# AdaLN block with attention and eight experts: first half reordered, routing exponentials moved to ScalarE, gate and up of experts 1 and 2 as three products

## The chip, the cores and the metric

One Trainium2 chip, all eight cores, each running the same program on its own 256 of the 2048 tokens. No core waits for another. The metric is device time in microseconds of the slowest core, the median over executions. The profile shows one execution; its span runs from the first to the last instruction of a core.

## The reference

`x` is 2 x 1024 x 128. Six modulation vectors come from `silu(c) @ wmod`. What follows is a layer norm, a small attention over segments of four tokens, a residual, a second layer norm, and a mixture of eight experts in which every token goes through every expert with weights from two softmaxes.

```
mod = (_silu(L0_c) @ L0_wmod).reshape(L0_c.shape[0], 6, 1, -1)
sa, ca, ga, sb, cb, gb = ...
h = _layernorm(x) * (1 + ca) + sa
x = x + ga * _L0_attn_ref(h, ...)
h = _layernorm(x) * (1 + cb) + sb
x = x + gb * _L0_ffn_ref(h, ...)

# _L0_ffn_ref
router_probs = softmax(x @ w_router)
gate_weights = softmax(x @ w_gating / 0.1)
g, u = x @ w_gate[e], x @ w_up[e]            # 128 x 512 for each of 8 experts
expert_out = (silu(g) * u) @ w_down[e]
cw = router_probs * gate_weights ; cw = cw / (sum(cw) + 1e-9)
out = sum over e of expert_out[e] * cw[e]
```

## The kernel before

Everything is written by hand, with semaphores; the order on each engine is the order in which its block is written. A core holds its 256 tokens as two tiles of 128 (`TILES`), and features lie on partitions in the expert stage, so that a moving operand has 256 columns.

**SyncE** issues all loads on one queue: `x`, then `mod_a` (weights of the first shift and scale), `attn_qk`, `attn_v`; it then waits for `attn_qk` to land, and issues `late` and the eight experts (`w_raw[:, e]`, 768 KB each, L260).

**First half** (TensorE L477 to L573). `mod_a` gives shift and scale; the normalised tokens are transposed (`xT`), scaled to `hT` by ScalarE (L348), and go through q and k (L508, L509), products on VectorE, scores (L522), an exponential on ScalarE (L361, `s_exp`), values (L531) weighted by the probabilities (`pv`, L644 on VectorE), the transposed attention output `oT` (TensorE L551, bias added by ScalarE L370), and the projection (L556). Statistics, `rstd` on GpSimd (L270), and two transposes then give `h2`, the moving operand of all experts. Between these steps stand matmuls on a zero tile, `warm(...)` (L407), whose numbers are in `WARM`; nothing reads what they write.

**Second half.** A loop over `PAIRS` = 16 pairs; two pairs make an expert, a pair is two chunks of 128 hidden features. For each pair TensorE makes gate (`g_ps`) and up (`u_ps`), ScalarE silu (L339), VectorE the product `act_f` (L691), and TensorE the down product three pairs later (`LAG` = 3). Gate and up come in two forms. `exact` (L424) multiplies fp32 by fp32. `three` (L429 to L431) splits the weights and `h2` into a high and a low fp32r part and sums three products, lo x hi, hi x hi and hi x lo. The high part `w_hi` is made by ScalarE (L332), the low part `w_lo` by GpSimd (L247), one half expert (128 x 512) per instruction. `FIRST_SPLIT` = 3 says that experts 0, 1 and 2 use `exact` and 3 to 7 use `three`. `HI_AT` says after which pair's silu ScalarE makes which `w_hi`; GpSimd makes all ten `w_lo` in a row once `cw_ready` and `h2_lo_ready` are there. The routing weights are made on VectorE from logits (L465, behind the first gate product): the two softmaxes' exponentials are a polynomial of order 6 there (`route_args`, `route_exp`), spread over pairs 0 to 2. ScalarE needs one table for exp and another for silu, and loads the second at L362, behind `s_exp`.

TensorE waits ahead of a pair's gate for the silu of two pairs before (one of two PSUM banks), ahead of its up for that pair's `act_f`.

## Time and profile before

| | us |
|---|---|
| median of 3 runs | 68.19 (67.09 to 68.30) |
| profiled execution, slowest core | 67.47 |
| its span on the slowest core (core 2) | 65.3 |
| spans of cores 0 to 7 | 64.4, 64.2, 65.3, 63.8, 64.3, 64.8, 64.2, 64.8 |
| TensorE busy, share of the span | 92% |
| VectorE, ScalarE, GpSimd | 48%, 39%, 33% |

The profiled execution's own time is 2.2 us longer than its span. The page also divides the span in 40 slices of 1.63 us; TensorE is at nine tenths or more in nearly all, and the transfers run from slice 1 to slice 17. Times in the rows further down are microseconds from the span's start of the core that is named.

### The profile page before, as it was taken

The numbers are of one execution on the slowest core, as the hardware profiler recorded it, in microseconds if no ns is written. First come the engines' busy times: TensorE is split into PE (matmuls) and PEld (weight loads), VectorE is DVE, ScalarE is ACT, GpSimd is POOL, SyncE is SP. The second block draws the span as 40 slices with busy tenths as digits, with TensorE's granted clock in tenths as the row PEclk, the third lists the DMA queues.
The fourth block names the chain that finished last, engine by engine and source line by source line (L and its number), as shares of the span: only waits on it lengthen the run. The fifth ranks groups of instructions, "written<-read, shape, count | busy, mean of one in ns | idle before, by whom it ended". The sixth has DMA issues, their size and how long they took to land.

```text
span 65.3 us, 1078 instructions; the slowest of 8 cores (63.8 to 65.3 us)
## 1 busy us (share of the span) xinstructions
PE 60.3 (92%) x378; PEld 54.6 (84%) x378; DVE 31.2 (48%) x93; ACT 25.7 (39%) x52; POOL 21.9 (33%) x40
## 2 busy tenths in 40 slices
PE   3979978999998999999999999999999999999950
PEld 3959957999795888888878898989999999999940
DVE  1057217381164188786046424540890953548540
ACT  5210164290435248660097365666463123303000
POOL 4437924606031000006999926436720000000000
PEclk9999999999999999999999999999999999999999
DMA  0934999998999999950000000000000000000002
GB/s 0 189 75 140 188 185 245 260 354 222 290 346 352 309 339 380 342 219 4 0 0 10 0 0 0 0 0 5 0 0 0 0 0 10 0 0 0 0 0 80
DMA packets 2165, 7.42 MB, mean 114 GB/s; under 512 B 240, under 2 KB 1008, under 8 KB 2160
## 3 DMA queue, kind: packets, MB, share of 16 engines
q1 hardware_dynamic: 2016, 7.29, 37.9%
q10 hardware_dynamic: 144, 0.07, 0.4%
q8 instruction: 3, 0.05, 0.3%
q14 instruction: 2, 0.02, 0.1%
HBM read 7.22 MB, written 0.13 MB: 113 GB/s over the span
## 4 chain that ended last, share of the span: by engine, by line
PE 81%; DMA 5%; ACT 3%; DVE 3%; issue 1%; POOL 1%; SPq 1%; DVEq 0%; ACTq 0%
PE e L424 20%; PE g L424 8%; PE u L424 8%; DMA mod_a_sb<-mod_a 5%; PE g L430 4%; PE g L429 4%; PE u L430 4%; PE u L431 4%; PE u L429 4%; PE g L431 4%; PE m L407 3%; PE m L417 3%; PE m L585 3%; PE m L522 2%; PE g L551 2%; PE g L491 2%
## 5 line engine op out<-in xcount | busy, mean ns | idle before, releaser
L247 POOL TENSOR_TENSOR w_lo<-w_raw,w_hi 128x512 fp32r<-128x512 f32 x10 | 12.8, 1301 | 15.1 <-DVE h_lo L791 10.1
L691 DVE TENSOR_TENSOR act_f<-silu_g,u 128x512 f32<-128x512 f32 x16 | 11.0, 686 | 14.4 <-PE u L431 10.4
L339 ACT ACTIVATE silu_g<-g 128x512 f32<-128x512 f32 x16 | 9.5, 594 | 14.5 <-PE g L431 11.3
L424 PE MATMUL e<-act_f,w_raw 128*128 128x256 f32 x56 | 14.6, 386 | 0.0
L424 PEld LDWEIGHTS e<-act_f,w_raw 128*128 128x128 f32 x56 | 9.8, 189 | 1.4
L407 PE MATMUL m<-idle 128*128 128x128 f32 x42 | 7.9, 347 | 1.1 <-DVE idle L716 1.1
L407 PEld LDWEIGHTS m<-idle 128*128 128x128 f32 x42 | 7.2, 258 | 1.1 <-DVE idle L716 1.1
L429 PE MATMUL g<-h_hi,w_lo 128*128 128x256 f32 x20 | 7.5, 373 | 0.0
L424 PE MATMUL g<-h,w_raw 128*128 128x256 f32 x24 | 6.3, 383 | 0.2 <-ACT h L379 0.2
L424 PE MATMUL u<-h,w_raw 128*128 128x256 f32 x24 | 6.2, 382 | 0.0
L332 ACT ACTIVATE w_hi<-w_raw 128x512 fp32r<-128x512 f32 x10 | 6.2, 621 | 0.0
L430 PE MATMUL g<-h_hi,w_hi 128*128 128x256 f32 x20 | 5.6, 279 | 0.0
L431 PE MATMUL g<-h_lo,w_hi 128*128 128x256 f32 x20 | 5.6, 278 | 0.0
L424 PEld LDWEIGHTS g<-h,w_raw 128*128 128x128 f32 x24 | 4.4, 190 | 0.9 <-ACT h L379 0.4
L424 PEld LDWEIGHTS u<-h,w_raw 128*128 128x128 f32 x24 | 4.5, 190 | 0.6
L698 DVE SCALAR_TENSOR_TENSOR part<-e,gates,cwB 128x256 f32<-128x256 f32 x7 | 3.4, 480 | 2.5 <-PE e L424 2.2
L430 PE MATMUL u<-h_hi,w_hi 128*128 128x256 f32 x16 | 4.5, 279 | 0.0
L429 PE MATMUL u<-h_hi,w_lo 128*128 128x256 f32 x16 | 4.5, 278 | 0.0
L431 PE MATMUL u<-h_lo,w_hi 128*128 128x256 f32 x16 | 4.5, 278 | 0.0
L429 PEld LDWEIGHTS g<-h_hi,w_lo 128*128 128x128 f32 x20 | 3.8, 189 | 0.3
L430 PEld LDWEIGHTS g<-h_hi,w_hi 128*128 128x128 f32 x20 | 3.8, 189 | 0.3
L431 PEld LDWEIGHTS g<-h_lo,w_hi 128*128 128x128 f32 x20 | 3.8, 188 | 0.0
(153 smaller groups left out, 89.8 us busy)
## 6 DMA issues: line engine op xcount, KB each, us to landing
w_raw<-experts SPq DMA_DIRECT2D x8, 768.0 KB, 14.6
late_sb<-late SPq DMA_DIRECT2D x1, 264.0 KB, 3.5
attn_qk_sb<-attn_qk SPq DMA_DIRECT2D x1, 192.0 KB, 3.9
attn_v_sb<-attn_v SPq DMA_DIRECT2D x1, 192.0 KB, 3.9
x<-xs SPq DMA_DIRECT2D x1, 132.0 KB, 2.5
mod_a_sb<-mod_a SPq DMA_DIRECT2D x1, 128.0 KB, 3.6
out_t<-acc SPq DMA_DIRECT2D x1, 64.0 KB, 1.6
out_t<-acc ACTq DMA_DIRECT2D x1, 64.0 KB, 1.6
```

Source lines behind the costliest of these rows:

```text
L247: eng.tensor_tensor(w_lo[:, e, m, :], w_raw[:, e + FIRST_SPLIT, m, :], w_hi[:, e, m, :].bitcast(F32), ALU.subtract).then_inc(w_lo_done, 1)
L332: act.activation(w_hi[:, e, m, :], w_raw[:, e + FIRST_SPLIT, m, :], ACT.Copy).then_inc(w_hi_done, 1)
L339: act.activation(silu_g[:, p % 2, :], g_ps[p % 2][:, :], ACT.Silu).then_inc(silu_done, 1)
L407: pe.matmul(bank[:, 0:P], idle[:, :], idle[:, :], start=True, stop=True)
L417: last = pe.matmul(last_ps[t], w_raw[:, E - 1, 2, tile(first + c)], act_f[:, p % RING, c * N + t * P:c * N + (t + 1) * P], start=p == IN_P ...
L424: return pe.matmul(out, w_raw[:, e, m, tile(chunk)], moving, start=first, stop=end)
L429: pe.matmul(out, w_lo[:, e - FIRST_SPLIT, m, tile(chunk)], hi[:, :], start=True, stop=False)
L430: pe.matmul(out, w_hi[:, e - FIRST_SPLIT, m, tile(chunk)], hi[:, :], start=False, stop=False)
L431: return pe.matmul(out, w_hi[:, e - FIRST_SPLIT, m, tile(chunk)], lo[:, :], start=False, stop=True)
L585: last = pe.matmul(m_ps[(i + 1) % 2][:, c * N:(c + 1) * N], pick_r[:, 2 * i + c, :], cwT[:, :], start=True, stop=True)
L691: dve.tensor_tensor(act_f[:, p % RING, :], silu_g[:, p % 2, :], u_ps[p % 2][:, :], ALU.mult).then_inc(act_done, 1)
L698: dve.scalar_tensor_tensor(out=part[:, e % 2, :], in0=e_ps[e % 2][:, 0:N], scalar=gates[:, GB:GB + 1], in1=cwB[:, e, :], op0=ALU.mult, op1 ...
```

## The change

Loads: `attn_qk` is issued ahead of `mod_a`, and SyncE waits for it before `attn_v`, not behind it.

First half: tile 1 of `hT` and of `oT` goes from ScalarE to VectorE. The product for the value bias moves ahead of `v_w`'s. The three products of the late modulation (`mod_b_ps`) move from ahead of the output weights to behind the projection. `WARM` becomes start 8 (7), mod 1 (3), probs gone (3), x1 1 (4).

Split: `FIRST_SPLIT` = 1, so experts 1 and 2 use `three` as well, and there are 14 half experts to split, not 10. ScalarE makes the first two `w_hi` around `out_wT` and the third behind `x1`; GpSimd makes the first two `w_lo` ahead of the second `rstd`.

Routing: logits go ahead of the first gate product. VectorE only makes the peak and a shift from it; ScalarE takes four exponentials (128 x 8 each) straight from PSUM, and loads silu's table behind them, where it had done so behind `s_exp`. `h2_hi`, `h2_lo` and the weights (`route_weights`) come ahead of pair 0.

```diff
-FIRST_SPLIT = 3
-HI_AT = {0: 1, 1: 2, 2: 3, 3: 4, 4: 5, 5: 6, 6: 7, 7: 8, 8: 9, 9: 10}
-WARM = {"start": 7, "mod": 3, "k": 1, "probs": 3, "x1": 4, "x2": 3, "h2": 2}
+FIRST_SPLIT = 1
+HI_AT = {0: 4, 1: 5, 2: 6, 3: 7, 4: 8, 5: 9, 6: 10, 7: 11, 8: 12, 9: 13, 10: 14}
+WARM = {"start": 8, "mod": 1, "k": 1, "x1": 1, "x2": 3, "h2": 2}
...
             sp.dma_start(x[:, :], xs).then_inc(x_in, 16)
+            sp.dma_start(attn_qk_sb[:, :], attn_qk).then_inc(attn_qk_in, 16)
             sp.dma_start(mod_a_sb[:, :], mod_a).then_inc(mod_a_in, 16)
-            sp.dma_start(attn_qk_sb[:, :], attn_qk).then_inc(attn_qk_in, 16)
+            sp.wait_ge(attn_qk_in, 16)
             sp.dma_start(attn_v_sb[:, :], attn_v).then_inc(attn_v_in, 16)
-            sp.wait_ge(attn_qk_in, 16)
             sp.dma_start(late_sb[:, :], late).then_inc(late_in, 16)
...
+            for i in range(2):
+                split_low(pool, i)
+            rstd_of(1)
             pool.wait_ge(mod_b_raw, 1)
...
-            rstd_of(1)
...
             act.activation(s_exp[:, :], s_arg[:, :], ACT.Exp, scale=1.0 / math.sqrt(HD)).then_inc(exp_done, 1)
-            act.preload_act_table(ACT.Silu)
+            split_to(1)
             act.wait_ge(out_w_up, 1)
             act.activation(out_wT[:, :], out_w_ps[:, 0:D], ACT.Copy).then_inc(out_w_ready, 1)
+            split_to(2)
...
+            act.wait_ge(r_shifted, 1)
+            for a in range(GROUPS):
+                act.activation(e_out[:, a * E:(a + 1) * E], logits_ps[:, a * E:(a + 1) * E], ACT.Exp, scale=(1.0, 1.0 / GATE_TEMP)[a % 2],
+                               bias=r_shift[:, a:a + 1]).then_inc(r_exp_done, 1)
+            act.preload_act_table(ACT.Silu)
             for p in range(PAIRS):
```

How the rows move on three engines follows. ScalarE before, from the attention's exponential (`s_exp`) to the first silu:

```order
L361 ACTIVATE s_exp<-s_arg 128x48
L362 ACT_TABLE_LOAD
L364 ACTIVATE out_wT<-u 128x128
L367 ACTIVATE raw_mods<-u 128x3
L370 ACTIVATE oT<-g,b_v 128x128 x2
L373 ACTIVATE x<-e 128x128 x2
L376 ACTIVATE xn<-xn,rstd 128x128
L379 ACTIVATE h<-g,raw_mods,cb_one 128x128
L339 ACTIVATE silu_g<-g 128x512
```

And the same stretch in the changed kernel, where `w_hi` is a half expert's high part and `h_hi` that of `h2`:

```order
L355 ACTIVATE s_exp<-s_arg 128x48
L326 ACTIVATE w_hi<-w_raw 128x512
L358 ACTIVATE out_wT<-u 128x128
L326 ACTIVATE w_hi<-w_raw 128x512
L362 ACTIVATE oT<-g,b_v 128x128
L365 ACTIVATE x<-e 128x128 x2
L326 ACTIVATE w_hi<-w_raw 128x512
...
L377 ACTIVATE h_hi<-h 128x256
L380 ACTIVATE e_out<-m,r_shift 128x8 x4
L382 ACT_TABLE_LOAD
L333 ACTIVATE silu_g<-g 128x512
```

Three `w_hi` now stand among the first half's copies, one of them ahead of `out_wT`, and the table load stands right ahead of the first silu.

GpSimd before, from the diagonal of the attention gate (`ga_diag`) on; the second `rstd` is the one of the second layer norm:

```order
L312 TENSOR_TENSOR ga_diag<-ident,gates 128x128
L314 TENSOR_SCALAR cb_one<-raw_mods 128x1
...
L287 TENSOR_TENSOR gates<-gate_abs,gate_sign 128x1
L270 TENSOR_TENSOR rstd<-var_eps,minus_half 128x2
L247 TENSOR_TENSOR w_lo<-w_raw,w_hi 128x512 x10
```

The same in the changed kernel:

```order
L304 TENSOR_TENSOR ga_diag<-ident,gates 128x128
L237 TENSOR_TENSOR w_lo<-w_raw,w_hi 128x512 x2
L260 TENSOR_TENSOR rstd<-var_eps,minus_half 128x2
L309 TENSOR_SCALAR cb_one<-raw_mods 128x1
...
L237 TENSOR_TENSOR w_lo<-w_raw,w_hi 128x512 x12
```

Two `w_lo` have come ahead of that `rstd`, and twelve are left for the expert stage.

TensorE before, from the values (`m<-a_qkv,hT`) to the transposes of `x1`; rows with `idle` are the warm matmuls:

```order
L531 MATMUL m<-a_qkv,hT 128x128 x4
L536 MATMUL u<-c_silu,late_sb 128x128 x3
L540 MATMUL u<-ga_diag,late_sb 128x128
...
L407 MATMUL m<-idle 128x128 x3
L551 MATMUL g<-ident,pv 128x128 x6
L556 MATMUL e<-out_wT,oT 128x128 x2
L407 MATMUL m<-idle 128x128 x4
L561 MATMUL e<-ident,x 128x128 x2
```

The same in the changed kernel:

```order
L532 MATMUL m<-a_qkv,hT 128x128 x4
L537 MATMUL u<-ga_diag,late_sb 128x128
...
L546 MATMUL g<-ident,pv 128x128 x6
L551 MATMUL e<-out_wT,oT 128x128 x2
L555 MATMUL u<-c_silu,late_sb 128x128 x3
L406 MATMUL m<-idle 128x128
L560 MATMUL e<-ident,x 128x128 x2
```

The late modulation's three products have gone behind the projection, and the warm matmuls ahead of `pv`'s products are gone.

## Rows read from the trace of the kernel before

**Rows 1.** Chain that ended last, core 2: start, us, engine, tile, line.

```profile
19.09 0.74 POOL rstd L270
...
21.31 1.13 PE g L424 x4
...
29.79 0.86 PE g L424 x4
...
31.52 0.86 PE e L424 x4
...
35.82 0.12 PE g L429
...
37.24 0.43 PE m L585 x2
```

**Rows 2.** Busy time by stretch, core 2: stretch, us, PE, PEld, DVE, ACT, POOL, PEclk, DMA.

```profile
21.31:62.95 41.64, 41.60 (x254) 37.36 (x254) 22.20 (x58) 17.99 (x33) 12.82 (x10) 1.00 0.17 62
...
62.95:65.00 2.05, 0.00 (x0) 0.00 (x0) 0.35 (x1) 0.00 (x0) 0.00 (x0) 1.00 0.22 64
65.00:65.30 0.30, 0.00 (x0) 0.00 (x0) 0.00 (x0) 0.00 (x0) 0.00 (x0) 0.75 0.00 0
```

**Rows 3.** SyncE's issues with landings: experts 1, 2 on core 4; 1 on core 2.

```profile
6.75 0.43 SPq L260 DMA_DIRECT2D w_raw<-experts  x1
...
DMA to landing us min/median/max: 9.9/9.9/9.9
...
7.23 0.43 SPq L260 DMA_DIRECT2D w_raw<-experts  x1
...
DMA to landing us min/median/max: 12.1/12.1/12.1
...
6.42 0.43 SPq L260 DMA_DIRECT2D w_raw<-experts  x1
...
DMA to landing us min/median/max: 8.8/8.8/8.8
```

**Rows 4.** Timeline of core 4: start, us, engine, line, operation, count, idle before.

```profile
11.75 0.24 ACT L361 ACTIVATE s_exp<-s_arg 128x48 f32<-128x48 f32 x1
12.01 1.28 ACT L362 ACT_TABLE_LOAD   x1
12.80 1.02 DVE L644 TENSOR_TENSOR pv<-m,probs 128x384 f32<-128x384 f32 x2
...
13.32 0.28 ACT L364 ACTIVATE out_wT<-u 128x128 f32<-128x128 f32 x1
...
14.68 1.50 PE L551 MATMUL g<-ident,pv 128*128 128x128 f32 x12
...
15.55 0.37 ACT L370 ACTIVATE oT<-g,b_v 128x128 f32<-128x128 f32 x1 [1.89 <-PE g L551]
16.06 1.07 PE L556 MATMUL e<-out_wT,oT 128*128 128x128 f32 x4
```

**Rows 5.** The page's costliest groups: line, engine, busy, mean ns, idle before.

```profile
L247 POOL TENSOR_TENSOR w_lo<-w_raw,w_hi 128x512 fp32r<-128x512 f32 x10 | 12.8, 1301 | 15.1 <-DVE h_lo L791 10.1
...
L339 ACT ACTIVATE silu_g<-g 128x512 f32<-128x512 f32 x16 | 9.5, 594 | 14.5 <-PE g L431 11.3
...
L332 ACT ACTIVATE w_hi<-w_raw 128x512 fp32r<-128x512 f32 x10 | 6.2, 621 | 0.0
```

**Rows 6.** The page's issues of the first loads, median us to landing.

```profile
attn_qk_sb<-attn_qk SPq DMA_DIRECT2D x1, 192.0 KB, 3.9
...
mod_a_sb<-mod_a SPq DMA_DIRECT2D x1, 128.0 KB, 3.6
```

**Rows 7.** Timeline of the warm matmuls: core 2, twice, then core 3.

```profile
1.10 3.35 PE L407 MATMUL m<-idle 128*128 128x128 f32 x14 [1.10 <-DVE idle L716]
...
5.91 1.41 PE L407 MATMUL m<-idle 128*128 128x128 f32 x6
...
4.87 0.83 PE L407 MATMUL m<-idle 128*128 128x128 f32 x6
```

More of the change, by code:

```diff
@@ L315, in _ @@
             gate(GB).then_inc(gb_ready, 1)
-            rstd_of(1)
             pool.wait_ge(cw_ready, 1)
             pool.wait_ge(h2_lo_ready, 1)
-            for i in range(2 * (E - FIRST_SPLIT)):
+            for i in range(2, 2 * (E - FIRST_SPLIT)):
                 split_low(pool, i)
@@ L345, in _ @@
             act.wait_ge(mod_a_ready, 1)
-            for t in range(TILES):
-                act.wait_ge(xT_up, t + 1)
-                act.activation(hT[:, tile(t)], xT_ps[t][:, 0:P], ACT.Identity, scale=mods[:, CA:CA + 1], bias=mods[:, SA:SA + 1]).then_inc(h_ready, 1)
+            act.wait_ge(xT_up, 1)
+            act.activation(hT[:, tile(0)], xT_ps[0][:, 0:P], ACT.Identity, scale=mods[:, CA:CA + 1], bias=mods[:, SA:SA + 1]).then_inc(h_by_act, 1)
             act.activation(hT[:, N:N + STEP], xT_ps[0][:, 0:STEP], ACT.Identity, scale=mods[:, CA:CA + 1], bias=mods[:, SA:SA + 1]).then_inc(h_wrapped, 1)
@@ L361, in _ @@
             act.activation(s_exp[:, :], s_arg[:, :], ACT.Exp, scale=1.0 / math.sqrt(HD)).then_inc(exp_done, 1)
-            act.preload_act_table(ACT.Silu)
+            split_to(1)
             act.wait_ge(out_w_up, 1)
             act.activation(out_wT[:, :], out_w_ps[:, 0:D], ACT.Copy).then_inc(out_w_ready, 1)
+            split_to(2)
             act.wait_ge(b_v_ready, 1)
-            act.wait_ge(mod_b_up, 1)
-            act.activation(raw_mods[:, GB:CB + 1], mod_b_ps[:, 0:3 * P:P], ACT.Copy).then_inc(mod_b_raw, 1)
-            for t in range(TILES):
-                act.wait_ge(oT_up, t + 1)
-                act.activation(oT[:, tile(t)], oT_ps[t][:, 0:P], ACT.Identity, bias=b_v[:, :]).then_inc(oT_ready, 1)
+            act.wait_ge(oT_up, 1)
+            act.activation(oT[:, tile(0)], oT_ps[0][:, 0:P], ACT.Identity, bias=b_v[:, :]).then_inc(oT_by_act, 1)
             for t in range(TILES):
@@ L459, in up @@
                     pe.wait_ge(silu_done, p - 1)
-                for c in range(2):
-                    last = exact(g_ps[p % 2][:, c * N:(c + 1) * N], e, 0, first + c, h2[:, :], True, True)
-                last.then_inc(g_up, 1)
                 if p == 0:
@@ L466, in up @@
                     last.then_inc(logits_up, 1)
+                for c in range(2):
+                    last = exact(g_ps[p % 2][:, c * N:(c + 1) * N], e, 0, first + c, h2[:, :], True, True)
+                last.then_inc(g_up, 1)
                 if p >= 2:
@@ L504, in _ @@
             last.then_inc(bias_up, 1)
[L506 removed]
+            pe.wait_ge(h_by_act, 1)
+            pe.wait_ge(h_by_dve, 1)
             pe.wait_ge(a_qk_ready, 1)
@@ L513, in _ @@
             pe.matmul(ga_ps[:, 2 * P:3 * P], ga_w, c_silu[:, :].to_broadcast([P, P]), start=True, stop=True).then_inc(ga_up, 1)
+            pe.matmul(bias_v_ps[:, 3 * P:4 * P], in_wT_v, col(V_B).to_broadcast([P, P]), start=True, stop=True).then_inc(bias_v_up, 1)
             pe.matmul(joint_ps[:, 2 * D:3 * D], v_w, in_wT_v, start=True, stop=True).then_inc(a_v_up, 1)
@@ L523, in _ @@
             last.then_inc(scores_up, 1)
-            pe.wait_ge(ga_raw, 1)
-            pe.matmul(bias_v_ps[:, 3 * P:4 * P], in_wT_v, col(V_B).to_broadcast([P, P]), start=True, stop=True).then_inc(bias_v_up, 1)
             pe.wait_ge(a_v_ready, 1)
@@ L532, in _ @@
             last.then_inc(v_up, 1)
+            pe.wait_ge(gate_ready, 1)
             pe.wait_ge(late_in, 16)
-            for slot, i in enumerate((GB, SB, CB)):
-                last = pe.matmul(wide(mod_b_ps, slot), late_w[i], c_silu[:, :].to_broadcast([P, P]), start=True, stop=True)
-            last.then_inc(mod_b_up, 1)
-            pe.wait_ge(gate_ready, 1)
             pe.matmul(out_w_ps[:, 0:D], out_w, ga_diag[:, :], start=True, stop=True).then_inc(out_w_up, 1)
@@ L543, in _ @@
                 pe.matmul(proj_ps[t][:, 0:D], out_b_rep[:, :], ga_diag[:, :], start=False, stop=False)
-            pe.wait_ge(arg_ready, 1)
-            warm(WARM["probs"], score_ps)
             pe.wait_ge(b_v_ready, 1)
@@ L554, in _ @@
             for t in range(TILES):
-                pe.wait_ge(oT_ready, t + 1)
+                pe.wait_ge((oT_by_act, oT_by_dve)[t], 1)
                 pe.matmul(proj_ps[t][:, 0:D], oT[:, tile(t)], out_wT[:, :], start=False, stop=True).then_inc(proj_up, 1)
+            pe.wait_ge(arg_ready, 1)
+            for slot, i in enumerate((GB, SB, CB)):
+                last = pe.matmul(wide(mod_b_ps, slot), late_w[i], c_silu[:, :].to_broadcast([P, P]), start=True, stop=True)
+            last.then_inc(mod_b_up, 1)
             warm(WARM["x1"], score_ps)
@@ L772, in _ @@
             dve.tensor_copy(acc[:, :], x1T_ps).then_inc(acc_set, 1)
-            route_args()
+            route_shift()
+            dve.wait_ge(h2_hi_ready, 1)
+            dve.tensor_tensor(h2_lo[:, :], h2[:, :], h2_hi[:, :].bitcast(F32), ALU.subtract).then_inc(h2_lo_ready, 1)
+            route_weights()
             for p in range(PAIRS):
```

79 lines of the change are left out of this document (29 added, 50 removed).

## The prediction

> **What bounds the kernel now.** I read the chain of waits first, on core 2, the slowest. From 21.31 us, where the first gate product starts, it is TensorE alone [rows 1]. The table by stretch says the same: between 21.31 and 62.95 TensorE is busy for 41.60 of 41.64 us [rows 2]. So the expert stage is a sum of matmuls. I call its start T. From T to the end of the span core 2 takes 65.3 - 21.31 = 44.0 us, and that is all product time and a short tail. Whatever the first half does moves T; whatever the split does shortens the 44.0.
>
> Ahead of T the chain hops between engines (one of its steps is GpSimd's `rstd` at 19.09, 0.74 us long [rows 1]), so I went to the timeline, and to the loads. The loads matter because the change lets the first half wait for the second expert's weights, which nothing in the first half reads before. So the third view is SyncE's queue with its landings, on the cores where they are late. On core 4 expert 1 is issued at 6.75 and lands 9.9 us later, at 16.65; expert 2 at 7.23 + 12.1 = 19.3 [rows 3].
>
> **The split.** A pair's gate and up as `exact` go from 29.79 to 31.52, 1.73 us; as `three` from 35.82 to 37.24, 1.42 us [rows 1]. Four pairs change form: 4 x (1.73 - 1.42) = **1.25 us off** the stage. This is the surest term, since TensorE has no idle time there. Twelve `w_lo` in the stage at 1.30 us are 15.6 us of GpSimd's time, and 14 `w_hi` at 0.62 are 8.7 us of ScalarE's [rows 5]; over 42 us both fit.
>
> **Start of the expert stage.** Logits only change places with the first gate product, 0. But silu now has a chain ahead of it: logits (about 0.5 us from T), peak and shift (about 0.5 with the waits between), four exponentials at not more than the 0.24 us of `s_exp` [rows 4] (near 0.9), the table load 1.28 [rows 4], silu 0.59 [rows 5]. The first silu ends at T + 3.8. TensorE needs it for the third pair's gate, behind logits and two exact pairs, 0.5 + 2 x 1.73 = T + 4.0. It just fits; the product of the first `act_f` behind it is needed at T + 4.7 and comes at T + 4.5. I take **+0.1** for this, between 0 (all fits) and 0.6 (exponentials as slow as three of `s_exp`'s steps each).
>
> How long a table load takes needs a second look, as a switch of tables now lies where it can be seen. In the row it is 1.28 us, from 12.01 to 13.29, and `out_wT` starts at 13.32 [rows 4], so nothing follows the load. The Trainium skill, ScalarE: Activation LUTs, What ACT_TABLE_LOAD costs, puts a drain of about 1.38 us on top of a load of 1.283 us. The trace agrees with the load and shows no drain behind it. By the page's figure (an estimate) the first silu would end near T + 5.2 and TensorE would lose about 1.3 us rather than 0.1.
>
> **The first half, by engine alone.** Without waits for experts it would get shorter. Gone from ahead of `pv`'s products are three late products and three warm ones (12 passes near 0.11 us, 1.3 us), and one bias product. That is why the products of `pv`, which ran from 14.68 to about 16.05 on core 4 with their operand ready from about 13.3 [rows 4], can end near 14.4. The parallel `hT` and `oT` tiles are worth some tenths more. Against this, `mod_a` now lands behind `attn_qk`: 1.5 to 1.7 us from 3.6 and 3.9 us to landing [rows 6] means a landing near 5.2 to 5.5, about 0.5 later than core 2 has it, which the two warm matmuls fewer (0.9 us of the six passes' 1.41 [rows 7]) pay for.
>
> **The first half, with its new waits.** ScalarE now has `w_hi` of expert 1 ahead of `out_wT` and of `oT`. `s_exp` ends at 11.99 on core 4; expert 1 lands at 16.65 [rows 3, 4]. ScalarE stands for over 4 us, with `out_wT` and `oT` queued behind. Do the loads come earlier in the changed kernel? SyncE is released earlier (by about 1.1 us, as `attn_qk` is second in the queue), but has `attn_v`, 192 KB in 1.5 KB rows, to send behind that point, about another 1.1 us. I take no shift; bounds are 1.0 us earlier and 0.5 later.
>
> From the landing L = 16.65 on the slowest such core:
>
> - ScalarE: `w_hi` 0.62, `out_wT` 0.28, `w_hi` 0.62, `oT` 0.37 [rows 4, 5]: the projection starts at L + 1.95 = 18.6. Before, it started at 16.06 there [rows 4].
> - GpSimd: behind the first `w_hi` two `w_lo` of 1.30, so it is free for `rstd` at L + 0.65 + 2.6 = L + 3.3. `var_eps` is there at about the same time (projection 0.5, statistics 0.9 behind L + 1.95).
> - `rstd` 0.74, and from its end (19.83) to T before it took 21.31 - 19.83 = 1.5 us [rows 1].
>
> T = 16.65 + 3.3 + 0.74 + 1.5 = **22.2**. The third `w_hi` waits for expert 2 (19.3), ends at 19.95, and is within this. The slowest core before had T = 21.31, so this is **+0.9** on the maximum (core 2, whose experts I did not put late, gains; core 4 becomes the slowest).
>
> **The clock behind the wait.** With `pv`'s products done at 14.4 and the projection at 18.6, TensorE has nothing to do for 4.2 us on core 4; the warm matmuls that filled this place are out. What the profile has on such an idle time is the end of the span: last matmul at 62.95, granted clock 1.00 until 65.00 and 0.75 as a mean over 65.00 to 65.30, so it fell about 2.2 us into the idleness [rows 2]. A mean of 0.75 is part at 2.4 GHz, part at 1.2. At the start, where the engine comes from rest, a warm pass takes 3.35 / 14 = 0.24 us, and on core 3 0.83 us for six a little later, 0.14 with the overlap [rows 7]. So passes cost double until the clock is up, which took from 1.10 to before 4.87 on core 3 (I take 3.4 us) and beyond 5.91 on core 2, near 6.0 us [rows 7]. Half of this time is lost if TensorE is the bound in it: 1.7 to 3.0 us. I take **+1.7**, the low end, since part of the time lies where it waits for others.
>
> The Trainium skill, TensorE: Matmul & The Clock Gate, HAM oscillation, says that a long wait for a DMA between bursts of matmuls brings the clock down, and the next burst starts cold. It speaks against this change, and the rows at the end of the span agree. By it the lost time is paid, without it the sum is lower by the whole term.
>
> **The sum**, on the profiled execution's own time: 67.47 + 0.9 (T) - 1.25 (split) + 0.1 (first silu) + 1.7 (clock) = **68.9 us**. The median of the runs shown is 68.19, 0.7 above that execution; I leave my sum on the profiled one.
>
> **Rivals.**
>
> A, the forecast: the wait for expert 1, and the clock falls on a late core. 68.9, own range 68.2 to 69.8. Chance 0.43.
>
> B: the same wait, but TensorE keeps its clock, as it did in every pause before the last product. 68.9 - 1.7 = 67.2. For it: the fall was seen only behind the last matmul. Against: 4.2 us is longer than the 2.2 after which it fell. 0.23.
>
> C, the other side: the experts land earlier, because SyncE is released earlier and `attn_v` costs the queue nothing. At 1.4 us earlier L is 15.25, T = 20.8, the idle time 2.8 us with luck on the clock: 67.47 + (20.8 - 21.31) - 1.25 + 0.1 = 65.8. It decides from L below 15.6 on all eight cores: T = 21.1 and 66.1. For it: on core 2 expert 1 landed at 6.42 + 8.8 = 15.2 [rows 3]. Against: it has to be so on every core, and core 4 was 1.4 us later in the same execution. 0.22.
>
> D: more is lost: the clock comes back only inside the expert stage, where TensorE never waits, and takes as long as on core 2 at the start: 3.0 rather than 1.7, 70.2. 0.12.
>
> **How the numbers follow.** Leaving out the far half of D and the near edge of C, the range is 65.9 to 70.4. About 2% is what a measurement of this kernel can tell from no change. C gives faster (0.22). B and the lower half of A are within 2%: 0.23 + 0.20 = 0.43. The upper half of A and D are slower: 0.35. The point is A's.
>
> **What would show it.** Right: on the slowest core ScalarE's `w_hi` idles on the load of `w_raw` for 2 us or more ahead of `out_wT`; TensorE's idle time ahead of the projection; GpSimd's two `w_lo` end directly ahead of `rstd`; a granted clock below 1 between about 17 and 25 us on cores whose experts land late; split pairs of 1.42 us from the third on; first silu ending 3.8 us behind T. Wrong: expert 1 there before `s_exp` ends, a clock of 1.00 everywhere (B or C), or TensorE idle ahead of the third pair's gate.

## The result and the profile after

Over 15 executions of each, interleaved, the kernel before has a median of 67.25 us (66.79 to 68.56), the changed one 68.99 us (67.43 to 73.87). The ratio is 1.0098, with a 95% interval of 1.0061 to 1.0135: the changed kernel is about 1% slower. The ratio leaves out the slower executions of both kernels, among them seven of the changed kernel in which neighbouring cores ran at a lower clock (71.4 to 73.9 us; the kernel before has none above 68.6), and the experiments come back to those.

The profiled execution took 67.74 us; its cores (span, mean granted clock of TensorE):

```profile
core 0: 65.6 us, clock 0.974
...
core 5: 63.0 us, clock 1.000
core 6: 65.7 us, clock 0.974
...
```

Before, the spans were 63.8 to 65.3 us. Now the best core is 0.8 us faster than the best before, and two cores, those whose clock is not 1, are 0.3 and 0.4 us slower than the slowest before. The kernel's time is that of the slowest.

Core 6 is one of the two. Its timeline on ScalarE, TensorE and GpSimd (start, us, engine, line, operation, idle time before with its releaser), which answers to [rows 4]:

```profile
11.36 0.24 ACT L355 ACTIVATE s_exp<-s_arg 128x48 f32<-128x48 f32 x1 [1.79 <-DVE s_arg L629]
15.92 0.63 ACT L326 ACTIVATE w_hi<-w_raw 128x512 fp32r<-128x512 f32 x1 [4.31 <-DMA w_raw<-experts]
16.45 0.26 ACT L358 ACTIVATE out_wT<-u 128x128 f32<-128x128 f32 x1
16.61 0.62 ACT L326 ACTIVATE w_hi<-w_raw 128x512 fp32r<-128x512 f32 x1
17.13 0.36 ACT L362 ACTIVATE oT<-g,b_v 128x128 f32<-128x128 f32 x1
...
16.62 2.50 POOL L237 TENSOR_TENSOR w_lo<-w_raw,w_hi 128x512 fp32r<-128x512 f32 x2 [5.14 <-ACT w_hi L326]
19.36 0.73 POOL L260 TENSOR_TENSOR rstd<-var_eps,minus_half 128x2 f32<-128x2 f32 x1 [0.24 <-DVE var_eps L620]
...
13.30 1.39 PE L546 MATMUL g<-ident,pv 128*128 128x128 f32 x11
17.64 0.89 PE L551 MATMUL e<-out_wT,oT 128*128 128x128 f32 x4 [2.95 <-ACT oT L362]
...
22.56 0.62 PE L461 MATMUL m<-late_sb,h 128*128 128x16 f32 x4 [0.16 <-ACT h L374]
```

ScalarE waits 4.31 us for expert 1. `out_wT` and `oT` stand behind it, TensorE is idle for 2.95 us ahead of the projection, and GpSimd's two low parts end just ahead of `rstd`. The expert stage begins, with the logits, at T = 22.56. The page gives the same as a share: of the chain that ended last, 15% is the transfer of `w_raw`.

What the clock made of it, core 6 by stretch (us, PE, PEld, DVE, ACT, POOL, PEclk, DMA, GB/s):

```profile
14.80:17.60 2.80, 0.00 (x0) 0.00 (x0) 0.35 (x1) 1.57 (x4) 0.97 (x1) 1.00 0.95 301
17.60:19.00 1.40, 1.36 (x8) 1.40 (x9) 0.73 (x4) 0.38 (x2) 1.40 (x2) 0.63 1.00 320
...
20.00:21.00 1.00, 1.00 (x7) 1.00 (x6) 0.29 (x1) 0.42 (x2) 0.82 (x5) 0.50 1.10 375
21.00:22.00 1.00, 1.00 (x9) 1.00 (x9) 0.02 (x1) 0.00 (x0) 0.55 (x3) 0.81 0.91 326
...
22.56:63.31 40.75, 40.71 (x270) 37.42 (x270) 21.42 (x46) 20.33 (x39) 15.24 (x12) 1.00 0.13 47
```

No matmul between 14.80 and 17.60 with the clock still at 1.00; it falls with the first products behind the wait and is 0.50 (1.2 GHz) from about 18.0 to 21.4. It is whole again ahead of T, so the expert stage does not pay for it. The last row answers to [rows 2]: from T to the last matmul 40.75 us, where core 2 before had 41.64, so 0.89 us less. The tail behind it is as before, 2.4 us.

The new routing, core 6, ScalarE:

```profile
23.64 0.74 ACT L380 ACTIVATE e_out<-m,r_shift 128x8 f32<-128x8 f32 x4 [0.62 <-DVE r_shift L653]
24.40 1.28 ACT L382 ACT_TABLE_LOAD   x1
25.69 0.60 ACT L333 ACTIVATE silu_g<-g 128x512 f32<-128x512 f32 x1
```

The first silu ends at 26.29 = T + 3.73, and follows the table load after 0.01 us. TensorE does not stop behind it.

**One number ties all cores.** The spread of T is the spread of L, the landing of expert 1. On the six cores whose clock held, L is 14.35 to 16.23 us and T - L is 5.57 or 5.58 us on every one. Core 3, where the load lands at 16.23:

```profile
16.26 0.63 ACT L326 ACTIVATE w_hi<-w_raw 128x512 fp32r<-128x512 f32 x1 [2.66 <-DMA w_raw<-experts]
21.81 0.62 PE L461 MATMUL m<-late_sb,h 128*128 128x16 f32 x4 [0.16 <-ACT h L374]
```

On cores 0 and 6 T - L is 6.28 and 6.66: the clock costs 0.70 and 1.08 us there.

### The profile page after: what moved, and what is told of

Its sections match the earlier page's. It is cut to its first block, busy times and chain, and to the rows that moved or that the text cites. A ratio compares the mean times of both kernels' runs of the same rounds, so it can differ in the third digit from the quotient of the medians.

```text
span 65.7 us, 1091 instructions; the slowest of 8 cores (63.0 to 65.7 us)
## 1 busy us (share of the span) xinstructions
PE 58.2 (89%) x380; PEld 53.7 (82%) x380; DVE 30.6 (47%) x83; ACT 27.6 (42%) x58; POOL 26.9 (41%) x46
## 4 chain that ended last, share of the span: by engine, by line
PE 69%; DMA 20%; SPq 2%; ACT 2%; issue 2%; DVE 1%; ACTq 0%
PE e L423 20%; DMA w_raw<-experts 15%; DMA attn_qk_sb<-attn_qk 5%; PE g L428 5%; PE g L430 5%; PE u L428 5%; PE u L429 5%; PE g L429 5%; PE u L430 5%; PE g L423 3%; PE m L416 3%; PE u L423 3%; PE m L584 3%; PE m L406 2%; PE u L555 2%
## 5 line engine op out<-in xcount | busy, mean ns | idle before, releaser
L237 POOL TENSOR_TENSOR w_lo<-w_raw,w_hi 128x512 fp32r<-128x512 f32 x14 | 17.7, 1284 | 18.3 <-ACT w_hi L326 14.0
L326 ACT ACTIVATE w_hi<-w_raw 128x512 fp32r<-128x512 f32 x14 | 8.7, 624 | 4.3 <-DMA w_raw<-experts 4.3
L428 PE MATMUL g<-h_hi,w_lo 128*128 128x256 f32 x28 | 10.2, 364 | 0.0
L430 PE MATMUL g<-h_lo,w_hi 128*128 128x256 f32 x28 | 7.9, 282 | 0.0
L429 PE MATMUL g<-h_hi,w_hi 128*128 128x256 f32 x28 | 7.9, 281 | 0.0
L428 PE MATMUL u<-h_hi,w_lo 128*128 128x256 f32 x24 | 6.8, 282 | 0.0
L690 DVE TENSOR_TENSOR acc<-acc,part 128x256 f32<-128x256 f32 x7 | 4.6, 656 | 0.2
L429 PEld LDWEIGHTS u<-h_hi,w_hi 128*128 128x128 f32 x24 | 4.5, 188 | 0.0
L428 PEld LDWEIGHTS u<-h_hi,w_lo 128*128 128x128 f32 x24 | 4.5, 188 | 0.0
L430 PEld LDWEIGHTS u<-h_lo,w_hi 128*128 128x128 f32 x24 | 4.5, 188 | 0.0
```

What stands on the lines that cost most here:

```text
L237: eng.tensor_tensor(w_lo[:, e, m, :], w_raw[:, e + FIRST_SPLIT, m, :], w_hi[:, e, m, :].bitcast(F32), ALU.subtract).then_inc(w_lo_done, 1)
L326: act.activation(w_hi[:, e, m, :], w_raw[:, e + FIRST_SPLIT, m, :], ACT.Copy).then_inc(w_hi_done, 1)
L428: pe.matmul(out, w_lo[:, e - FIRST_SPLIT, m, tile(chunk)], hi[:, :], start=True, stop=False)
L429: pe.matmul(out, w_hi[:, e - FIRST_SPLIT, m, tile(chunk)], hi[:, :], start=False, stop=False)
L430: return pe.matmul(out, w_hi[:, e - FIRST_SPLIT, m, tile(chunk)], lo[:, :], start=False, stop=True)
L690: dve.tensor_tensor(acc[:, :], acc[:, :], part[:, e % 2, :], ALU.add).then_inc(acc_done, 1)
```

## The experiments

T of each core below is the start of the first product that reads `h2`, L the landing of expert 1's load. "At 0.81" is a granted clock of 13/16 of full speed. Experiments of one group ran on one chip with the kernel before beside them; a ratio is to that kernel, with its 95% interval.

### First group: which part of the change costs what (before: 67.3 us)

**Late split.** The early high and low parts move behind the first half.

```diff
-            split_to(1)                      # ScalarE, ahead of out_wT
-            split_to(2)                      # ahead of oT
-            split_to(3)                      # behind x1
+            split_to(1)                      # behind x1
+            split_to(2)                      # behind h2_hi
-            for i in range(2): split_low(pool, i)   # ahead of rstd_of(1)
+            for i in range(2): split_low(pool, i)   # behind gate(GB)
```

> The changed kernel with the early splits taken out of the first half: the first w_hi goes behind the copies of x1, the second ahead of the routing exponentials, and GpSimd makes the first two w_lo behind the gate of the experts, so neither out_wT nor the second rstd waits for expert 1. Theory (the wait for the second expert's load is what the change lost): T, the start of the expert stage, falls from 22.5 us on the slowest core to about 19.8, with 43.1 us behind it as in the changed kernel: span near 62.9, time near 65.0, ratio to before 0.965, and a granted clock of 1.00 in the first half. Rival (the first half is no shorter by engine alone, since mod_a lands later and warm matmuls were all that left): T near 21.3, ratio 0.99.

**Fill.** Ten warm matmuls between `pv`'s products and the projection (`+ warm(10, score_ps)`).

> The changed kernel with ten more warm matmuls (20 passes, 2.2 us) on TensorE between the products of pv and the projection, where it waits for the load. Theory (the clock falls because of the idle time and costs about 1 us on the late cores): the clock stays at 1.00 on all cores, T on a core whose expert 1 lands at 16.2 is 21.7 rather than 22.5, ratio 0.995 to 1.00. Rival (the clock falls for another reason or costs nothing): ratio 1.01 as the changed kernel, or above, as the warm matmuls are themselves in the way.

**Load order.** `attn_qk` behind `mod_a` again, SyncE's wait behind `attn_v`.

> The changed kernel with the loads issued in the order of before: mod_a, attn_qk, attn_v, then the wait for attn_qk. Theory (expert 1 lands when it did before, the new order only moved 192 KB behind the wait): landing of expert 1 within 0.5 us, T and ratio within 0.5% of the changed kernel, 1.01. Rival (the new order is what gets the experts in earlier): landings 0.5 to 1 us later, ratio 1.02.

**No early split.** `FIRST_SPLIT = 3`, before's `HI_AT`, no early high or low parts; the rest of the change stays.

> The changed kernel with the split undone: experts 0 to 2 exact as before, no w_hi or w_lo in the first half; the reordered first half, the loads and the routing on ScalarE stay. Theory: T near 19.8 as nothing waits for expert 1, and 41.64 + 0.2 us of products behind it, with 2.35 us of tail: span near 64.0, ratio 0.98. Rival (the first half is no shorter by engine alone): T near 21.3, ratio 1.00 to 1.005.

Measured, medians: 71.4, 72.2, 71.7 and 72.3 us. None of the forecasts of a gain came true on the kernel's time, and one thing is behind all four: in 21 of 23 executions one to three pairs of neighbouring cores (0 and 1, 2 and 3, ...) went to 0.81 about 5 to 6 us behind T and stayed there (spans of 68 to 72 us). The cores that did not fall still answer the question:

- Without the early parts T is 18.9 to 19.9 us on seven of eight cores (late split), and those of them that did not fall have spans of 62.3 to 63.0 us. The wait for expert 1 is worth up to 3 us of T on a late core: with the load landing at 16.74 us T is 19.58 there (T - L = 2.84, not 5.57).
- The eighth core, at T = 21.16, has no wait for an expert: its clock rose only at 10.5 us. The old load order shows why. Core 3 of the changed kernel, then core 3 with the old order of loads:

```profile
5.80 1.20 PE L490 MATMUL g<-c_silu,mod_a_sb 128*128 128x128 f32 x4 [0.91 <-DMA mod_a_sb<-mod_a]
...
8.50 0.93 PE L502 MATMUL m<-x,attn_qk_sb 128*128 128x128 f32 x4
```

```profile
4.68 0.99 PE L490 MATMUL g<-c_silu,mod_a_sb 128*128 128x128 f32 x4
...
6.38 0.61 PE L502 MATMUL m<-x,attn_qk_sb 128*128 128x128 f32 x4
```

`mod_a` lands behind `attn_qk`, TensorE stops for 0.91 us in its warm-up, and the same four products take 0.93 instead of 0.61 us: passes cost double until 9.2 us there. In the old order the clock was up by 7 us on all eight cores.

- The fill did keep the clock: no core at half speed behind the wait. But on core 6 the matmuls ran to 18.9 where `oT` was ready at 17.3, so they stood in the way. With the late rise of the clock beside it (up at 9.4 to 10.2 us on four cores) T was 20.7 to 22.9. On core 1, whose clock was up at 4.6 us, they had ended ahead of `oT`, and T - L is 5.58.
- The old load order left two cores at half clock from 18.0 to 21.4 us, as the changed kernel has it, and no core without the early parts has this fall: it belongs to them. Expert 1 landed at 16.32 us at the latest (16.23 in the changed kernel), so the new order does not bring it in earlier. The two executions without a pair at 0.81 (68.0 and 68.1 us) give 1.012 [1.008, 1.016], as its theory said.

### Second group: GpSimd beside the loads (before: 69.5 us)

The rival then was that GpSimd's low parts, earlier in all four kernels, bring the pairs down.

**Low parts behind the loads** (`+ pool.wait_ge(w_in[E - 1], 16)` in the kernel without early split), and the same **with the old load order**; the kernel before **with early low parts** (its waits for `cw_ready` and `h2_lo_ready` gone); and the **first half only** (no early split, routing on VectorE as before).

> The version without the early splits (experts 0 to 2 exact), in which two to six cores had a granted clock of 0.81 from about 5 us behind T on, with one wait more: GpSimd starts its w_lo only when the last expert has landed, near 30 us, as it did by itself in the kernel before (29.9). Theory G (the lower clock comes when GpSimd's splits run beside TensorE, ScalarE and the loads): granted clock 1.00 on all cores, span 64.0 on most cores, time near 66.5, ratio 0.985. Rival F (the lower clock comes from something in the reordered first half or from the routing on ScalarE): unchanged, 71 to 73 us with two or more cores at a mean clock near 0.88.

> The first of these kernels (w_lo behind the last expert's landing) with the loads in the order of before too. Theory L (attn_qk first delays mod_a to 5.5 us and more, TensorE idles ahead of it, and on some cores its passes halve their time only at 9 to 10 us, which puts T 1.5 us later there): no core has T above 20.0, where core 3 had 21.1; slowest span near 63.6, time 65.8, ratio 0.978 if the clock stays. Rival: T of the slowest core stays at 21.

> The kernel before with one thing changed: GpSimd does not wait for cw_ready and h2_lo_ready ahead of its first w_lo, so that it starts near 24 us and not at 29.9, beside the loads. Nothing on TensorE waits for it sooner, so the chain is the same. Theory G: pairs of cores get a mean clock near 0.88 and the time is 71 to 73 us. Rival F: 67.3 us, ratio 1.00, clock 1.00.

> The version without the early splits and with the routing of before as well (polynomial on VectorE over pairs 0 to 2, silu's table behind s_exp, logits behind the first gate product): what is left of the change is the first half's order, its warm matmuls and the loads. GpSimd's w_lo starts near T + 8.6, about 28 us, when cw_ready comes. Theory G: clock 1.00 nearly everywhere, span 63.5 to 65 depending on when the clock rises, time 66.5, ratio 0.985 to 0.99. Rival F (the first half makes the clock fall): 71 to 73 us.

Medians 70.1, 68.4, 70.7 and 69.4 us. This chip could not decide it: here the kernel before itself goes to 0.81 for part of the expert stage on all cores (mean clock 0.92 to 0.96 on cores 4 to 7, 0.985 on the others), and the four did so too (the third on cores 4 to 7 alone in four of its six executions). One execution of 323 us is left aside. Three things can be read. The second has T at 18.6 to 19.5 us on all eight cores, as its theory said: with the old order the clock rises early everywhere. It is faster than all executions of before in all of its nine but one (67.6 to 68.6, one 70.3, against 69.2 to 71.0). The third is 1.2 us slower in the median, but its times overlap with those of before (69.9 to 71.3).

### Third group: which of the two waits (before: 67.3 us)

**Low parts behind rstd.** Only GpSimd's two low parts move, behind `gate(GB)`. **High parts behind x1.** Only ScalarE's `split_to(1)` and `split_to(2)` go, so that `split_to(3)` makes all three behind `x1`. **Late split with the old load order** joins the two edits of the first group. **Low parts behind the loads, again**, with the old load order.

> The changed kernel, where only GpSimd's first two low parts move behind the second rstd; ScalarE's first high parts stay where they were. Theory (ScalarE's wait carries it): oT still stands behind the first high part, the projection starts at the landing L of expert 1 plus 1.95, statistics are ready at L + 3.4, as late as GpSimd was free before. T changes by at most 0.2 us on the cores where L is 15.5 us or later, and the granted clock still falls there. Rival (GpSimd's two low parts of 1.25 us each ahead of rstd are the wait): T 0.6 us or more earlier there.

> The changed kernel, where only ScalarE's first two high parts move behind the first residual x1, so that out_wT and oT no longer stand behind a load; GpSimd's first two low parts stay ahead of rstd. Theory (there are two waits, each enough by itself): the projection starts near 15 us on all cores, but low parts need high parts, high parts need expert 1, and rstd stands behind two low parts: L + 0.65 + 2.5, then rstd. On cores with L of 15.5 us or later T stays at L + 5.4 to L + 6.6, within 0.3 us of the changed kernel at the same L, and TensorE's idle time of 2.5 us or more now lies behind the transposes of x1. Rival (ScalarE's wait alone carries it): T 1 us or more earlier on those cores.

> The changed kernel with two things undone: the first high parts and low parts of the weights behind the first half (as in the late-split experiment), and attn_qk behind mod_a again, SyncE's wait behind attn_v. Theory (wait plus loads): no step of the first half waits for an expert, and mod_a lands by 5 us on every core, so that the granted clock is up before 7.5 us on every core and T is 18.8 to 19.8 us on all eight, none at 21.1. From T to the end of the span 43.1 us where the clock holds: spans 61.9 to 62.9, time 64.1 to 65.1 us, a ratio near 0.96, the fastest of all kernels. Rival (neighbouring cores fall to a granted clock of 0.81 whenever their expert stages start early and together): the spans of the pairs that fall are 68 to 70, time 71 us or more, in more than half of the executions. Second rival (the clock's late rise has nothing to do with mod_a's landing): one core or more still at T above 20.8.

> The same kernel as in the experiment with the low parts behind the last load and the loads in the old order (three exact experts, no early high or low parts), a second time, on whatever chip this call has, beside the late split in the old order of loads. Theory (without the waits and with the clock up early, T is 18.8 to 19.8 us, the expert stage is that of before, 44.0 us): spans 62.8 to 63.8, ratio to before near 0.98 where before's clock is 1.00. Theory G (GpSimd's low parts beside loads, TensorE and ScalarE bring the clock of a pair of cores down): no core at 0.81 here, against some in the late split. Rival (the fall to 0.81 does not depend on where GpSimd's low parts lie): pairs at 0.81 here as often as there, time 71 us or more.

The first: T - L is 5.51 or 5.52 on the four cores whose clock held and whose expert 1 came behind 14 us, 6.58 to 6.67 on the three at half clock, against 5.57 and 6.28 to 6.66. ScalarE's wait carries it, GpSimd's place costs 0.06 us, as its theory said. Its time, 73.0 us (71.9 to 74.9 in four executions), is that of pairs at 0.81.

The second did worse than either theory said, and took 72.6 us (1.080 [1.075, 1.085]). Core 4:

```profile
15.47 1.06 PE L549 MATMUL e<-out_wT,oT 128*128 128x128 f32 x4
...
21.47 0.47 PE L563 MATMUL m<-ident,xn 128*128 128x128 f32 x1 [3.13 <-DVE xn L752]
...
17.78 2.49 POOL L237 TENSOR_TENSOR w_lo<-w_raw,w_hi 128x512 fp32r<-128x512 f32 x2 [5.47 <-ACT w_hi L326]
```

```profile
21.00:24.00 3.00, 2.53 (x11) 2.48 (x12) 1.26 (x4) 1.26 (x3) 1.15 (x6) 0.50 1.00 297
24.00:27.50 3.50, 3.50 (x9) 2.78 (x9) 1.95 (x13) 3.14 (x7) 0.81 (x1) 0.50 0.97 325
```

The projection starts at 15.47, without a wait. But the low parts now need high parts made behind `x1`, and `rstd` stands behind both. TensorE is idle for 3.13 us ahead of the last transposes (T is 22.81), and the clock is at 0.50 from 21 to 27.5 us, most of it inside the expert stage, and about as long on seven of eight cores: spans 66.9 to 70.8. On the two cores with L above 15.5 T - L is 6.31 and 6.61, as its first theory said; on the other six the landing no longer sets T (7.0 to 10.6). This is what rival D of the prediction describes, made by moving the same wait.

The third has T at 18.6 to 19.2 on all eight cores, as its first theory said; the mechanism of the first half is closed with it. And all eight cores went to 0.81 in three of four executions (70.7 us, 1.051 [1.045, 1.057]), as the rival said. The fourth clears GpSimd, on this chip. Core 5, which fell, by stretch (columns as above):

```profile
22.00:24.50 2.50, 2.50 (x13) 2.18 (x12) 1.67 (x6) 2.49 (x6) 0.00 (x0) 1.00 1.00 324
24.50:28.00 3.50, 3.50 (x16) 2.95 (x15) 1.59 (x3) 2.15 (x5) 0.00 (x0) 0.82 0.98 345
```

```profile
29.35 4.95 POOL L237 TENSOR_TENSOR w_lo<-w_raw,w_hi 128x512 fp32r<-128x512 f32 x4 [10.01 <-DMA w_raw<-experts]
```

The clock is at 0.82 from 24.5 us, GpSimd's first low part starts at 29.35. Low parts are not needed for the fall.

### Fourth group: first half or routing (before: 67.15 us, 13 executions)

**First half only, old load order.** The changed kernel's first half with before's routing, table load, split and order of loads. **Later start**: the fourth kernel of the third group with `WARM["h2"]` 9 instead of 2. **Expert 2 split**: the kernel before with `FIRST_SPLIT = 2`, `HI_AT` up to 12, GpSimd's two waits gone, and `h2_lo` ahead of the routing weights on VectorE. **Routing only**: the kernel before with logits ahead of the first gate, the exponentials and silu's table on ScalarE, `h2_hi`, `h2_lo` and the weights ahead of pair 0.

> The changed kernel's first half alone, in before's order of loads: routing polynomial on VectorE, silu's table behind s_exp, three exact experts, no early high or low parts. TensorE's first half is the early one, T 18.8 to 19.8 us. Theory T (a pair of neighbouring cores falls to a granted clock of 0.81 some 5 us behind T when both start the expert stage early and close together): pairs fall here too, in more than half of the executions, spans 68 to 70 there, time 71 us or more. Rival R (the routing on ScalarE, with what it lets start early on GpSimd and VectorE, brings the fall): no core at 0.81, T to the end 44.0 us, spans 62.8 to 63.8, time 65.0 to 66.0 us, ratio 0.975.

> The kernel with the low parts behind the last load, before's order of loads, three exact experts and routing on ScalarE, with seven more warm matmuls (14 passes of 0.11 us) between the last transposes and the logits: T moves by 1.5 us, from 18.8 to 19.8 us to 20.3 to 21.3 us, where before has it; nothing else is changed. Theory T (early start decides): no core at 0.81, time 66.5 to 67.5 us, the same as before within 1%. Rival R (routing on ScalarE decides), and the rival that the first half's emptier TensorE decides: pairs at 0.81 as without the delay, time 72 us or more.

> The kernel before, with gate and up of expert 2 alone as three products, its high parts made behind the first two silus and GpSimd's low parts without the waits for the routing weights and h2_lo, so about 6 us earlier; first half and routing as before. The split gives 2 x 0.30 = 0.6 us less from T to the end (43.4 instead of 44.0), T unchanged: time 0.6 us under before, ratio 0.991. Theory G (low parts beside the loads bring the clock of pairs down): cores at 0.81 in some executions, time 72 us there. Rivals T and R: none at 0.81.

> The kernel before with the routing of the changed one alone: logits ahead of the first gate, exponentials and silu's table on ScalarE ahead of the first silu, h2_hi, h2_lo and the weights ahead of pair 0; loads, first half and the three exact experts as before. T 19.8 to 21.3 us as before, less about 0.1 from the logits' place. First silu ends at T + 3.75, no stall of TensorE ahead of the third pair: time within 0.3 us of before, ratio 1.000 to 1.005. Theory T: no pair at 0.81 or only rarely. Rival R: pairs at 0.81 in more than half of the executions, time 71 us or more.

Measured: 65.72 us (0.980 [0.971, 0.988]); 66.85 (0.997 [0.994, 1.000]); 68.00 (1.012 [1.008, 1.017]); 73.53 (1.096 [1.090, 1.101]). Core 2 has a span of 63.3 us and a mean clock of 1.000 in the first, 70.6 us and 0.881 in the last.

**Added to the kernel before, the new routing brings the fall (in five executions of five); the early first half does not**, with T at 18.5 to 19.6 us and no core at 0.81 in four. That is against theory T. But rival R does not hold as it was written either: the later start has the same routing, and none of its cores fell in ten executions. The expert 2 split, with low parts from 23.5 us on beside the loads, had no core at 0.81 in four. ScalarE in the routing-only kernel with two stretches of it (columns as above), then ScalarE in the kernel before, core 2 of each:

```profile
21.87 1.28 ACT L377 ACT_TABLE_LOAD   x1
23.16 0.60 ACT L330 ACTIVATE silu_g<-g 128x512 f32<-128x512 f32 x1
23.66 0.62 ACT L323 ACTIVATE w_hi<-w_raw 128x512 fp32r<-128x512 f32 x1
24.18 0.59 ACT L330 ACTIVATE silu_g<-g 128x512 f32<-128x512 f32 x1
...
```

```profile
23.00:26.00 3.00, 3.00 (x15) 2.62 (x14) 1.78 (x6) 2.99 (x7) 1.55 (x2) 0.98 1.07 336
26.00:29.00 3.00, 3.00 (x13) 2.54 (x12) 1.35 (x2) 1.41 (x3) 2.98 (x3) 0.81 0.61 220
```

```profile
22.48 0.60 ACT L339 ACTIVATE silu_g<-g 128x512 f32<-128x512 f32 x1 [1.22 <-PE g L424]
22.97 0.62 ACT L332 ACTIVATE w_hi<-w_raw 128x512 fp32r<-128x512 f32 x1
24.65 0.60 ACT L339 ACTIVATE silu_g<-g 128x512 f32<-128x512 f32 x1 [1.06 <-PE g L424]
```

Silu waits for its table until T + 3.1 and then catches up: ScalarE is busy for 2.99 of 3 us, beside TensorE, VectorE and transfers at their full rate, and behind this the clock goes to 0.81. Before, a silu and a high part come every 1.7 us or so. That the crowding is the cause would be an inference from these rows, and others speak against it. The later start on core 2, then core 2 of the kernel without early split, in the very execution in which six other cores fell:

```profile
23.00:26.00 3.00, 3.00 (x15) 2.62 (x14) 1.79 (x6) 2.99 (x7) 0.00 (x0) 1.00 1.01 351
```

```profile
22.50:25.50 3.00, 3.00 (x16) 2.62 (x14) 1.83 (x5) 3.00 (x6) 1.75 (x2) 1.00 0.98 317
25.50:28.50 3.00, 3.00 (x15) 2.66 (x14) 1.14 (x2) 1.21 (x3) 3.00 (x3) 1.00 0.91 328
```

The same three full microseconds of ScalarE, and a clock of 1.00. So the crowding does not suffice. Between the routing-only kernel and the later start lie the first half, the seven warm matmuls ahead of T and GpSimd's low parts behind the loads; which of them keeps the clock is not shown. (The later start's T lies only 0.9 us behind that of the kernel without it, in the third group, not 1.5.)

The expert 2 split was to gain 0.6 us and lost 0.8. Core 1:

```profile
30.83 0.39 PE L427 MATMUL g<-h_hi,w_lo 128*128 128x256 f32 x1 [0.88 <-DVE h_lo L787]
...
23.46 1.27 POOL L247 TENSOR_TENSOR w_lo<-w_raw,w_hi 128x512 fp32r<-128x512 f32 x1 [3.86 <-ACT w_hi L330]
...
23.58 1.20 DVE L658 TENSOR_TENSOR e_frac<-e_arg,e_int 128x32 f32<-128x32 f32 x1
```

`e_frac` takes 1.20 us, 0.19 on core 2 of the kernel before, and ends at 24.78, just behind GpSimd's low part (24.73). So VectorE's polynomial was held up again and again, `h_lo` came late, and TensorE stood for 0.88 us of the 1.4 us that are missing. The Trainium skill, SBUF — State Buffer, Who interferes with whom, says that a VectorE instruction with two SBUF inputs contends with a GpSimd one that reads SBUF, and the one that comes second waits until the other is done; the rows agree. `act_f`, whose one input is in PSUM, stayed at 0.68 us. In the changed kernel most of this is out of the way, since its polynomial is gone.

### Fifth group: what in the routing (before: 69.15 us)

**Routing with later high parts** (`HI_AT = {3: 1, 4: 2, ...}`) and **routing with a later start** (`WARM["h2"]` 9), both on the routing-only kernel.

> The kernel before with the changed routing (as in the routing-only experiment), and every high part made three pairs later (HI_AT from 3: 1 on), so that ScalarE makes none, and GpSimd no low part, in the first 7 us behind T. In the routing-only kernel ScalarE is busy without a gap from the first silu at T + 3.1 to T + 6.3 (three silus that had waited, three high parts between them), where the kernel before has a silu and a high part every 1.7 us. Theory B (this crowding of ScalarE's and GpSimd's work beside TensorE's brings the fall to 0.81): no core at 0.81, T to the end as before, time within 0.5 us of before. Rival S (the late silus alone, or the order on TensorE, are enough): pairs at 0.81 in more than half of the executions, time 73 us or more.

> The kernel before with the changed routing, and seven more warm matmuls (14 passes of 0.11 us) behind the last transposes: T later by 1.5 us, nothing else. The same addition stood in the later-start experiment, where no core of ten executions fell to 0.81. Theory W (filled passes ahead of T, or the later T, keep the clock): no core at 0.81, time 1.3 to 1.6 us above before, 68.5 to 69.0 us. Rival: these passes have nothing to do with it, pairs at 0.81 in more than half of the executions, time 74 us or more.

69.27 and 69.98 us. This was again a chip on which the kernel before is at 0.81 for part of the stage, and the two kernels no longer (mean clocks 0.957 on cores 0 to 3 and 0.983 on 4 to 7). The first is level with before, the second 0.8 us above it by its later T. Neither tells what in the routing did it on the other chips; that stays open, and theories B and W with it.

## Why the prediction was wrong

The forecast was 68.9 us against an execution of 67.47, so 1.4 us or 2.1% slower. Measured is about 1.0% in the executions without a pair at 0.81, and 0.3 us in the profiled one (67.74). That the median, 68.99, is next to 68.9 is chance: of fifteen executions it is the slowest of the eight in which no pair fell, and the forecast did not know of the other seven. The side was right and so was the mechanism of the first half; two terms of the sum were too large, and what sets half of the executions was not in it. Wait and clock together were to put the latest T 2.6 us later; it is 1.25 us later (22.56).

**Landing, the first step that failed.** "T = 16.65 + 3.3 + 0.74 + 1.5 = 22.2" is L + 5.54, and T - L is 5.57 or 5.58 on every core whose clock held, so the chain behind L is right to 0.04 us. GpSimd's low parts and `var_eps` are there within 0.03 us of each other on the cores whose clock held, and with the low parts gone T - L is still 5.51: it is ScalarE's wait that carries the chain, and that the sum along GpSimd comes out right is partly luck. L was the mistake: the latest landing of one execution before (core 4), taken as that of the slowest core. The latest is now 16.23, and that core's T is 21.81, +0.5 on 21.31. On core 6, which ends last, L is 15.90 and T would be 21.48 without the clock: +0.2, not +0.9. Part of this is scatter: in the other traces of the first and third groups with the early first half the latest landing lies between 15.95 and 16.98.

**Clock, the second.** It fell where the prediction put it, on two cores of eight. "I take +1.7, the low end" was too much: 1.08 us on core 6, 0.70 on core 0. TensorE's idle time was 2.95 us on core 6, not 4.2, since `pv`'s products ended at 14.69 and the projection started at 17.64. At half speed TensorE was busy nearly all the time (1.36 of 1.40, 1.00 of 1.00 us), but part of the chain to T lies on other engines (`rstd` 0.73 us, as before), and some of the products were warm matmuls. The length of the idle time alone does not tell which core falls: core 0 fell behind 2.38 us, 1.2 us after its products had started again, and cores 4 and 7 held their clock behind 2.29 and 2.56. Early landings, below 15 us, left at most 1.15 us of idle time, so L moves both terms together. The Trainium skill, TensorE: Matmul & The Clock Gate, HAM oscillation, warned of a wait for a DMA between bursts of matmuls, and cores 0 and 6 agree.

**Split.** "4 x (1.73 - 1.42) = 1.25 us off". The third down product starts at these times in the chain of waits (start, us), core 2 before and core 6 after:

```profile
34.76 1.06 PE e L424 x4
```

```profile
34.81 1.06 PE e L423 x4
```

From T that is 13.45 and 12.25 us: **1.20 off**, with all four changed pairs behind it (the logits' change of place took nothing: the second pair's gate starts 2.44 us behind T in both). The term is right. But at the last matmul only 0.89 of it is left. Down products near the end, before, after, and in the kernel with the first half only:

```profile
52.72 0.86 PE e L424 x4
54.95 0.86 PE e L424 x4
```

```profile
52.90 0.86 PE e L423 x4
55.19 0.86 PE e L423 x4
```

```profile
52.80 0.86 PE e L428 x4
55.08 0.86 PE e L428 x4
```

The same twelve split products and four exact ones take 2.23 us before and 2.28 or 2.29 after, in each of the last six pairs or so, 0.3 us in all. It is not the split, as the third kernel has the second half of before and the slower pace. Nor is it the first half: the two kernels of the fifth group have that of before, and 2.28 or 2.29 as well. Every kernel with the slower pace holds the two small tiles `r_shift` and `sharpness`, and the three at 2.23 (before, early low parts, expert 2 split) do not; no run takes these tiles out by themselves, so what it is stays open.

**First silu.** Forecast T + 3.8, measured T + 3.73, no stall of TensorE. +0.1 was 0. The rival reading of the table load, a drain of 1.38 us (the Trainium skill, ScalarE: Activation LUTs, What ACT_TABLE_LOAD costs), is not seen: the silu starts 0.01 us behind it.

Together, for the slowest core: +0.2 (L) + 1.1 (clock) - 1.2 (split) + 0.3 (pace at the end) = +0.4, which is 65.7 - 65.3. The forecast terms gave +1.45.

**What no step had.** First, `mod_a`. That "the two warm matmuls fewer" pay for its later landing was wrong (and one more now stands at the start): it landed at 5.0 to 5.9 us, TensorE stopped in its warm-up, and on core 3 passes cost double until 9.2 us. In this trace that cost T nothing, as T - L is 5.58 there too; without the early parts it makes the slowest core (T = 21.16). Second, the fall of pairs of cores to 0.81, worth some 4 us in 7 of 15 executions of the changed kernel. Nothing in the trace before shows it. The routing, costed at 0.1 us, is the only part of the change that brought it by itself, on one chip; that it does so in the changed kernel is not shown, and its cause is open.

**The rivals.** Where no pair falls, the times (67.4 to 69.0 us) go from about B (67.2) to A (68.9): A's mechanism on two cores, B's on others. C needed L below 15.6 us on every core; five of eight were above it.

## What to carry to other kernels

An instruction that waits for a late load belongs behind everything on its in-order engine that others wait for: one early high part turned a landing at 16 us into the start of the expert stage, L + 5.57 on every core whose clock held, and on two cores the idle time it made in TensorE was paid a second time through the clock. Moving such a wait nearer to the dense stage can cost more than it saves, since the low clock then falls into the stage (72.6 us). Take a bundle of edits apart before it is judged: the reordered first half with the old load order and nothing else is the fastest kernel of all these, 65.72 us, 0.980 [0.971, 0.988] of the kernel before (four executions on one chip).

## What was not expected of the hardware

- Neighbouring cores (0 and 1, 2 and 3, 4 and 5, 6 and 7) fell together to 0.8125 of TensorE's clock, some 5 us into the dense stage, and stayed there to its end. A core's span is then 68 to 73 us where 63 to 65 are had. On two other chips the fall came about 7 to 9 us behind T, and the first was over after 5 to 15 us. The Trainium skill, TensorE: Matmul & The Clock Gate, Seeing it yourself, tells of a peak-current limit of 13/16 that takes a whole die once three of its cores run dense matmuls. The level agrees. The extent does not: in the routing-only kernel one execution had cores 2 and 3 alone at 0.88 in the mean and the other six at 1.00, and the kernel before, dense on eight cores, had none on three chips, and all on two others.
- The same kernel can differ by chip in this: the kernel with low parts behind the loads and the old load order took 68.4 us on one chip (0.985 and 0.957 in the mean) and 72.0 us on another (pairs at 0.88), where the kernel before had 69.5 and 67.3.
- The same matmuls ran 2.23 us a pair in the last pairs of the kernel before and 2.29 us in two other kernels, at a granted clock of 1.00 in all (above), and a VectorE instruction of 0.19 us took 1.20 us beside a GpSimd low part.
